# Fifteen tables by one-hot products instead of fourteen, with a new order of work in the first two

## The edit

A fifteenth table (1,250 rows, ten chunks, three of them compared by ScalarE) is picked, so 68 tiles are gathered instead of 72, and one more group of transposes stands among the picks. For tables 0 and 1 VectorE compares one chunk at a time with a scalar operand per partition (`own_row`) instead of two tensor operands. ScalarE makes table 0's distances between the pieces of its high part, and table 1's high part ahead of table 1's distances; ScalarE compares one chunk of table 1 instead of two. VectorE makes three one-hot chunks of table 1 before it waits for its high part.

```diff
--- before.py
+++ after.py
@@ -8,7 +8,7 @@
         1250, 12500, 1250, 1250, 1250, 12500, 12500, 1000, 1000, 1000, 1250, 1250, 1000, 1000,
         1000, 1250, 1250, 1250]
 
-PICK = 14
+PICK = 15
 PICKED = sorted(range(F), key=lambda f: (ROWS[f], f))[:PICK]
 GATHERED = [f for f in range(F) if f not in PICKED]
 SLOTS = GATHERED + PICKED
@@ -33,7 +33,9 @@
 LOWS = [cut(KR[0], [PIECE])] + [cut(k, LOW_CUT) for k in KR[1:]]
 LOW0 = [sum(len(p) for p in LOWS[:t]) for t in range(PICK + 1)]
 
-BY_ACT = [2, 2, 2, 2, 2, 2, 2, 2, 2, 2, 2, 3, 3, 3]
+BY_ACT = [2, 1, 2, 2, 2, 2, 2, 2, 2, 2, 2, 3, 3, 3, 3]
+
+ALONE = 2
 
 TWOS = -(-PICK // 2)
 ACT0 = [sum(BY_ACT[:t]) for t in range(PICK + 1)]
@@ -88,6 +90,7 @@
         emb = sb("emb", [P, B, F], f32)
 
         own_row_i = sb("own_row_i", [P, len(STEPS), KRMAX], i32)
+        own_row = sb("own_row", [P, KR[0]], f32)
         less_row = sb("less_row", [P, len(STEPS), KRMAX], f32)
         pick_id = sb("pick_id", [P, IDS_HELD, B], i16)
         home = sb("home", [P, 2, 2 * F, BLK // 4], f32)
@@ -299,6 +302,10 @@
             def make_onehots(t, k0, k1):
 
                 i, k = STEPS.index(KR[t]), k0
+                while t < ALONE and k < k1:
+                    dve.tensor_scalar(onehot[:, CHUNK0[t] + k, :], pick_id[:, t, :], own_row[:, k:k + 1], None,
+                                      ALU.is_equal).then_inc(onehot_dve, 1)
+                    k += 1
                 while k < k1:
                     c = CHUNK0[t] + k
                     n = min(k1 - k, HOT - c % HOT)
@@ -321,9 +328,10 @@
             dve.wait_ge(own_rows_made, len(STEPS))
             for i, k in enumerate(STEPS):
                 dve.tensor_copy(own_ps[:, i, 0:k], own_row_i[:, i, 0:k]).then_inc(own_row_ready, 1)
+            dve.tensor_copy(own_row[:, :], own_row_i[:, 0, 0:KR[0]]).then_inc(own_row_ready, 1)
             dve.wait_ge(row_ids_in, 16)
             dve.tensor_tensor(row_no[:, :], id_sb[:, 0, :], id_sb[:, 1, :].bitcast(f32), ALU.add).then_inc(row_no_ready, 1)
-            dve.wait_ge(own_row_ready, len(STEPS))
+            dve.wait_ge(own_row_ready, len(STEPS) + 1)
             for i, k in enumerate(STEPS):
                 dve.tensor_scalar(less_row[:, i, 0:k], own_ps[:, i, 0:k], -1.0, None, ALU.mult).then_inc(less_row_ready, 1)
             dve.wait_ge(pick_ids_in[0], 16)
@@ -332,11 +340,14 @@
                 dve.wait_ge(high_ready, j + 1)
                 split_low(0, PIECE * D * j, PIECE * D * (j + 1))
             for t in range(1, PICK):
+                dve.wait_ge(pick_ids_in[t], 16)
+                hots = cut(KR[t] - BY_ACT[t], HOT_CUT if t >= ALONE else [3, KR[t]])
+                if t < ALONE:
+                    make_onehots(t, DVE_K0[t] + hots[0][0], DVE_K0[t] + hots[0][1])
+                    hots = hots[1:]
                 dve.wait_ge(high_ready, PIECES0 + t)
                 if t >= TABLES_HELD:
                     dve.wait_ge(picked_done, CHUNK0[t - TABLES_HELD + 1])
-                dve.wait_ge(pick_ids_in[t], 16)
-                hots = cut(KR[t] - BY_ACT[t], HOT_CUT)
                 for i in range(max(len(hots), len(LOWS[t]))):
                     if i < len(LOWS[t]):
                         split_low(t, D * LOWS[t][i][0], D * LOWS[t][i][1])
@@ -385,16 +396,18 @@
                 at = t % TABLES_HELD
                 copy(high[:, at, 0:width(t)], table[:, at, 0:width(t)]).then_inc(high_ready, 1)
 
+            def away_from(t, n):
+
+                i, m, k = STEPS.index(KR[t]), ACT0[t] + n, ACT_K0[t] + n
+                if m >= AWAY:
+                    act.wait_ge(onehot_act, m - AWAY + 1)
+                act.activation(away[:, m % AWAY, :], pick_id[:, t % IDS_HELD, :], ACT.Abs,
+                               bias=less_row[:, i, k:k + 1]).then_inc(away_ready, 1)
+
             def make_away(t):
-
-                i = STEPS.index(KR[t])
                 act.wait_ge(pick_ids_in[t], 16)
                 for n in range(BY_ACT[t]):
-                    m, k = ACT0[t] + n, ACT_K0[t] + n
-                    if m >= AWAY:
-                        act.wait_ge(onehot_act, m - AWAY + 1)
-                    act.activation(away[:, m % AWAY, :], pick_id[:, t % IDS_HELD, :], ACT.Abs,
-                                   bias=less_row[:, i, k:k + 1]).then_inc(away_ready, 1)
+                    away_from(t, n)
 
             def make_onehots(t):
 
@@ -436,11 +449,14 @@
                 act.wait_ge(piece_in[j], 16)
                 n = PIECE * D
                 copy(high[:, 0, n * j:n * (j + 1)], table[:, 0, n * j:n * (j + 1)]).then_inc(high_ready, 1)
-            act.wait_ge(less_row_ready, len(STEPS))
-            make_away(0)
+                if j == 1:
+                    act.wait_ge(less_row_ready, len(STEPS))
+                    act.wait_ge(pick_ids_in[0], 16)
+                if 1 <= j <= BY_ACT[0]:
+                    away_from(0, j - 1)
             make_onehots(0)
+            split_high(1)
             make_away(1)
-            split_high(1)
             make_onehots(1)
             make_away(2)
             split_high(2)
```

## The program it belongs to

```python
e = jnp.stack([tbl_0[ids[:, 0]], ..., tbl_31[ids[:, 31]]], axis=1)   # 512 x 32 x 128
dot = jnp.einsum('bnd,bmd->bnm', e, e)
z = dot[:, iu, ju]                        # the 496 pairs above the diagonal
h = jnp.concatenate([z, dense_ctx], axis=1)
h = jnp.maximum(h @ W_top1 + b_top1, 0.0)   # 512
h = jnp.maximum(h @ W_top2 + b_top2, 0.0)   # 256
y = h @ W_top3                              # 1
```

## Baseline

| | us |
|---|---|
| median of 3 runs | 150.29 |
| the profiled execution's own time | 149.05 |
| its span in the profile | 147.2 |
| TensorE matmuls busy | 121.4 (82%) |
| TensorE weight loads busy | 97.9 (67%) |
| VectorE busy | 79.4 (54%) |
| ScalarE busy | 75.4 (51%) |
| GpSimd busy | 72.4 (49%) |

### Its profile

The page is one execution under the profiler, slowest core; times in us unless marked ns, Lnnn a source line. Parts: engine busy times, 40 slices in busy tenths (PEclk is TensorE's granted clock), DMA queues, the critical chain, the costliest instruction groups (busy, mean ns, idle before and its releaser), DMA issues.

```text
span 147.2 us, 2599 instructions
## 1 busy us (share of the span) xinstructions
PE 121.4 (82%) x1008; PEld 97.9 (67%) x1008; DVE 79.4 (54%) x100; ACT 75.4 (51%) x121; POOL 72.4 (49%) x80
## 2 busy tenths in 40 slices
PE   0595899989967999999898177939858999999993
PEld 0472667757744788887476075829637998999971
DVE  1926999899919999798997001203011033323200
ACT  3399937999709995999890041311213012210032
POOL 2877774777737775775677554460632700000000
PEclk9999999999996599999999978995995999999999
DMA  4895554666652676679312102253530831034000
GB/s 139 243 346 183 179 162 147 208 190 174 179 194 38 218 261 216 174 216 350 95 53 53 53 22 53 65 143 82 164 90 19 211 78 17 4 91 125 4 0 1
DMA packets 10990, 19.29 MB, mean 131 GB/s; under 512 B 2385, under 2 KB 7377, under 8 KB 10978
## 3 DMA queue, kind: packets, MB, share of 16 engines
q1 hardware_dynamic: 7234, 12.96, 28.8%
q0 software_dynamic: 2304, 4.72, 11.8%
q10 hardware_dynamic: 1440, 1.44, 3.0%
HBM read 17.02 MB, written 2.13 MB: 130 GB/s over the span
## 4 chain that ended last, share of the span: by engine, by line
PE 54%; DVE 17%; issue 8%; ACT 8%; another core or an unknown queue 7%; DMA 3%; SPq 1%; DVEq 0%
DVE onehot L309 12%; PE two_ps L526 9%; PE two_ps L575 8%; PE two_ps L528 8%; PE free_ps L566 8%; PE two_ps L566 8%; DVE low L296 5%; PE turn_ps L542 4%; DMA home<-picked 3%; PE free_ps L586 3%; ACT emb L376 3%; PE two_ps L586 2%; ACT away L396 2%; ACT onehot L406 2%
## 5 line engine op out<-in xcount | busy, mean ns | idle before, releaser
L287 POOL DMA_INDIRECT rows<-tables,row_no x72 | 71.5, 993 | 44.7 <-issue 18.9
L526 PE MATMUL two_ps<-onehot,high 128*128 128x512 f32 x118 | 52.3, 443 | 11.2 <-DVE low L296 5.2
L309 DVE TENSOR_TENSOR onehot<-pick_id,free_ps 128x1536 fp32r<-128x1536 int16 (+2 forms) x34 | 51.2, 1509 | 3.2 <-remote 3.2
L528 PE MATMUL two_ps<-onehot,low 128*128 128x512 f32 x118 | 49.3, 418 | 0.9 <-issue 0.9
L526 PEld LDWEIGHTS two_ps<-onehot,high 128*128 128x128 f32 x118 | 24.2, 205 | 22.7 <-issue 11.8
L528 PEld LDWEIGHTS two_ps<-onehot,low 128*128 128x128 f32 x118 | 24.1, 204 | 4.9 <-issue 0.5
L296 DVE TENSOR_TENSOR low<-home,high 128x512 fp32r<-128x512 f32 (+1 forms) x33 | 20.7, 628 | 6.0 <-ACT high L376 5.6
L396 ACT ACTIVATE away<-pick_id,less_row 128x512 f16<-128x512 int16 x31 | 20.5, 723 | 0.0
L406 ACT ACTIVATE onehot<-away 128x512 fp32r<-128x512 f16 x31 | 17.8, 628 | 0.7 <-PE two_ps L528 0.7
L376 ACT ACTIVATE emb<-turn_ps 128x512 f32<-128x512 f32 (+1 forms) x20 | 10.7, 548 | 14.0 <-PE turn_ps L542 10.2
L376 ACT ACTIVATE high<-home 128x1024 fp32r<-128x1024 f32 (+2 forms) x17 | 16.1, 947 | 3.2 <-DMA home<-picked 3.2
(11 more groups left out here) (32 smaller groups left out, 40.0 us busy)
## 6 DMA issues: line engine op xcount, KB each, us to landing
home<-picked SPq DMA_DIRECT2D x10, 512.0 KB
home<-picked SPq DMA_DIRECT2D x3, 640.0 KB
pick_id<-pick_ids SPq DMA_DIRECT2D x12, 128.0 KB
w_sb<-w SPq DMA_DIRECT2D x3, 512.0 KB
dot_out<-home SPq DMA_DIRECT2D x10, 128.0 KB, 2.5
rows<-tables,row_no POOLq DMA_INDIRECT x72
dot_out<-home ACTq DMA_DIRECT2D x6, 128.0 KB, 2.6
pairs<-dot_out SPq DMA_DIRECT2D x10, 64.0 KB, 2.0
```

The lines of the kernel that those rows point to most:

```text
L287: pool.indirect_dma_start(rows[:, k % ROWS_HELD, i, :], None, tables, bass.IndirectOffsetOnAxis(ap=row_no[:, c:c + 1], axis=0)).then_inc(r ...
L309: dve.tensor_tensor(onehot[:, c % HOT:c % HOT + n, :], ids, own, ALU.is_equal).then_inc(onehot_dve, n)
L526: pe.matmul(out, high[:, at, D * k:D * (k + 1)], onehot[:, c % HOT, :], start=(k == 0), stop=False)
L528: pe.matmul(out, low[:, at, D * k:D * (k + 1)], onehot[:, c % HOT, :], start=False, stop=(k == KR[t] - 1)).then_inc(picked_done, 1)
```

## On the chip

The kernel now needs 3.1% less time.

The kernel after takes 145.28 us (median of 10 runs, 144.59 to 150.95 us) against 150.21 us before: ratio 0.9689, 95% interval 0.9643 to 0.9735. It is 3.1% faster, where 151.3 us was forecast. The ratio leaves out disturbed runs, such as the one of 150.95 us.

What follows compares the result with a forecast made beforehand. VectorE's one-hot picks were taken to set the pace until about 80 us. 5.8 us for the new table, less 3.1 at the start and 1.5 behind the picks, made +1.2 on 150.29 us; predicted 151.3 us, range 148.4 to 153.6 us.

Steps and rivals of the forecast that it cites:

- Gathers run beside this, so four fewer free nothing that the end waits for: Pick stage: VectorE sets the pace until about 80 us, gathers run beside it ahead of the transposes; four fewer save nothing.
- The picks grow by about 5.8 us, and about 1.5 us come back behind them: Fifteenth table adds 5.8 us on VectorE; behind the picks, moved transposes and a smaller last copy save about 1.5 us.
- the sum: The fifteenth table's net in the forecast: 5.8 us more picks, about 1.5 us saved behind them, a loss of 4.3 us.
- The copy of one table instead of two: Behind the picks: the last copy of picked rows holds one table, saving half of 1.11 us.
- The start saves 3.1 us: Tables 0 to 2: earlier high parts let VectorE begin table 2 at 13.3 to 14.2 us instead of 16.83 us.
- Most of it from order and little from cheaper compares: Start: most of the roughly 3.1 us saving comes from the order of work, little from cheaper compares.
- Stalls move a run by 2 to 3 us, and may fall elsewhere: TensorE: short stalls move a run by 2 to 3 us and may fall elsewhere after the change.

## Afterwards

### Why the prediction was wrong

**The main cause.** The fifteenth table takes 4 gathers and, with them, one group of transposes out of the product stage. Before, these transposes freed a row buffer, and the burst of four gathers that followed stalled TensorE in product groups 4 and 5: 10.94 us before, 6.30 us after. With only that burst left out of the kernel before, and nothing else changed, those groups took 5.65 us and the kernel 144.47 us, 0.970 of its time (0.960 to 0.980); the whole change gives 0.9689. That these two are so near is partly chance. The change also adds the table's own work, 4.6 us where hardly any gather ran. What offset it isn't taken apart: fifteen tables with the old start took 0.9845 of the time (0.9699 to 0.999), and the new start alone, with fourteen tables, 1.018 (1.0045 to 1.0315).

**"Gathers run beside this, so four fewer free nothing that the end waits for": this step failed.** It reasoned that gathers which run ahead of the transposes hold nothing up, and put them at nothing. They cost TensorE's own progress: with 18 of 72 gathers the kernel took 125.9 us instead of 150.4 us. The rows for it were in the profile of before. TensorE's gaps are put down to "issue", and each series of them ends just behind a burst: the last gather ends at 98.62 and 108.48 us, full pace returns at 99.54 and 109.45 us, a lag of 0.92 and 0.97 us. The kernel after has the same lag in group 3 (98.98 and 99.89 us).

**"The picks grow by about 5.8 us, and about 1.5 us come back behind them": both terms were too large, and the net came near by luck.** With 17 or 18 gathers, fifteen tables cost 4.6 us more than fourteen (130.53 against 125.92 us), and the sum had 4.3 us. But the picks grew by 5.0 us; of the 5.88 us between the starts of two tables, from which the growth was read, 0.32 us were idle time, and the rest of the difference isn't explained. And almost nothing came back behind them: 46.9 us from the first product to the end with fourteen tables, 46.8 us with fifteen. The moved transposes shortened groups 2 and 3 from 4.47 to 3.78 us, and the last stretch grew by 0.8 us. The copy of one table instead of two was to save half of 1.11 us; the last copy took 1.02 us instead of 1.03 us.

**"The start saves 3.1 us": right on VectorE, not shown for the end.** VectorE began table 2 at 13.13 us instead of 16.83 us, 3.7 us sooner. With the new start alone the first product came 3.0 us sooner, yet the kernel took 150.85 us, ratio 1.018 to before: TensorE then crept in product group 0 until 90.86 us, about 2 us behind the end of the burst at 88.91 us. The gain was turned into a longer stall. With 18 gathers the new start took 125.87 us against 125.92 us with the old one, and their scatter leaves room for a gain of 3 us or for none.

**"Most of it from order and little from cheaper compares": held.** With two-source compares in the new order VectorE began table 2 at about 13.3 us instead of 13.13 us, and the kernel took 145.37 us, against 145.28 us. The compare itself did get cheaper: three in 1.27 us against 1.75 us. By the Trainium skill, "VectorE: DVE Perf Modes", section "Why `tensor_tensor` can't do 2×_2P or 4×", a one-source operation can use both read ports for one tensor and a two-source one can't; by that rule, the trace agrees in direction (0.42 against 0.58 us a chunk), though the two compares also differ in where the row numbers lie, in SBUF and in PSUM.

**"Stalls move a run by 2 to 3 us, and may fall elsewhere": the right thing seen, and the wrong size.** They were treated as noise around a sum. In the product groups 0 to 5 alone they and the low clock were worth 14 us (28.7 us before, 14.4 us with 18 gathers). The stall of groups 4 and 5 followed the place of the gathers in each of the runs that moved or left out its burst.

**What stays open.** Why a burst stalls TensorE isn't shown. It isn't how much DMA moves: groups 2 and 3 ran at 121 GB/s in 4.47 us without gathers, and at 108 GB/s in 9.86 us with them. It isn't the store of the dot products alone: with the burst held back until group 5 was done, the stores stayed, groups 4 and 5 took 5.44 us, and the stall came in the first dense layer with the gathers (151.64 us in all). TensorE's supply of instructions is a candidate that no run tested alone: the trace has eight instruction packets of 16 KB on one queue. The Trainium skill, "Runtime: NRT & Kernel Launch", section "Instruction fetch mechanics", has a sequencer refill its instructions by DMA in 16 KiB blocks, mostly hidden; the packets' size agrees, and with 18 gathers it was hidden, as one packet at 84 us and one at 88 us left no gap. In groups 4 and 5 before, the only such packet starts at 105.9 us, 0.5 us into the creeping, and full pace is back 3.5 us later; so the landing of this packet isn't what ends the stall, and a slow supply of another kind is neither shown nor excluded. Nor does a run tell GpSimd's issuing from the gathers' own data. ScalarE may be hit, too: in the kernel after it stood for 6.46 us until 28.05 us, with the transposes that it was to copy done at 19.90 us and the last gather beside it done at 26.24 us. No run tested that.

### What to carry to other kernels

An engine with idle time can still slow another one: look where the critical engine's gaps put down to "issue" end, and compare these moments with the bursts of every other engine. Before the gain of an earlier start is counted, ask what the later stages wait for; here the end of a burst of gathers stood between them. Where indirect gathers run beside hundreds of short matmuls, try them beside sparser work, in short bursts: four beside the first dense layer left a gap of 0.31 us in the kernel after, eight in a row there cost 5.9 us (38.74 against 32.81 us in the last stretch).

### What the runs showed of the hardware

- Beside bursts of indirect gathers TensorE issued its short matmuls one to six at a time, 0.7 us or more apart. Full pace came back 0.7 to 1.0 us behind the last gather of a burst of four, and 1.7 and 1.95 us behind two bursts of eight or more. With 54 of 72 gathers left out the kernel took 24 us less, part of it ahead of the products.
- The granted clock was 0.83 and 0.84 of full speed over product groups 2 to 5 before, so in part at the lower level of 1.2 GHz, and 1.00 with 18 gathers. It stood at 0.50 from 100 to 103 us, behind the stall that ended at 99.54 us.
- A copy of 512 columns per partition out of PSUM into strided rows took ScalarE 1.02 us, one of 1024 columns 1.03 us, both as the first work behind a wait.
